# B and C rows side by side in DRAM, four buffers for them, and a new order on every engine

**Profile.** The page is one execution under the profiler, slowest core; times in us unless marked ns, Lnnn a source line. Parts: engine busy times, 40 slices in busy tenths (PEclk is TensorE's granted clock), DMA queues, the critical chain, the costliest instruction groups (busy, mean ns, idle before and its releaser), DMA issues.

```text
span 210.2 us, 4528 instructions; the slowest of 8 cores (204.9 to 210.2 us)
## 1 busy us (share of the span) xinstructions
PE 177.3 (84%) x1548; PEld 134.0 (64%) x1548; DVE 155.7 (74%) x395; ACT 140.0 (67%) x252; POOL 63.3 (30%) x86
## 2 busy tenths in 40 slices
...
GB/s 120 159 82 119 201 127 88 167 166 223 263 251 203 270 357 285 247 16 66 54 188 101 144 135 212 27 163 218 157 186 30 42 75 59 0 5 0 3 16 12
DMA packets 23622, 27.53 MB, mean 131 GB/s; under 512 B 4848, under 2 KB 12920, under 8 KB 23600
## 3 DMA queue, kind: packets, MB, share of 16 engines
...
HBM read 25.62 MB, written 1.61 MB: 130 GB/s over the span
## 4 chain that ended last, share of the span: by engine, by line
PE 66%; DVE 12%; issue 9%; POOL 4%; DMA 3%; SPq 2%; ACTq 2%; ACT 1%; DVEq 0%; POOLq 0%
PE ps L894 18%; PE ps L877 11%; PE ps L816 7%; PE ps L796 5%; PE ps L881 5%; PE ps L652 3%; DVE maxq L1424 3%; PE ps L749 2%; PE ps L646 2%; DMA w2s<-in_w 2%; PE ps L756 2%; POOL probs_all L1220 2%; PE ps L784 2%; PE ps L739 2%; DMA front<-in_front 2%
## 5 line engine op out<-in xcount | busy, mean ns | idle before, releaser
L894 PE MATMUL ps<-w2s,mid 128*128 128x128 f32 x384 | 51.8, 278 | 0.0
L894 PEld LDWEIGHTS ps<-w2s,mid 128*128 128x128 f32 x384 | 47.7, 192 | 2.5 <-issue 1.5
L1250 POOL TENSOR_TENSOR ssm<-ssm 128x512 f32<-128x512 f32 x16 | 26.4, 1653 | 25.5 <-DVE ssm L1506 25.3
L877 PE MATMUL ps<-h2T,w1s 128*128 128x256 f32 x128 | 31.9, 385 | 0.0
L1078 ACT ACTIVATE mid<-ps,rest 128x256 f32<-128x256 f32 x64 | 26.7, 479 | 6.6 <-PE ps L877 4.0
L1022 ACT ACTIVATE probs_all<-ps 128x768 f32<-128x768 f32 (+1 forms) x24 | 20.5, 881 | 9.7 <-PE ps L784 9.6
L1424 DVE TENSOR_REDUCE maxq<-ps 128x2 f32<-128x256 f32 (+3 forms) x32 | 24.5, 811 | 2.1 <-PE ps L749 2.0
L970 ACT ACT_TABLE_LOAD x19 | 24.4, 1283 | 1.6 <-PEq L1694 1.3
L877 PEld LDWEIGHTS ps<-h2T,w1s 128*128 128x128 f32 x128 | 22.3, 190 | 3.6 <-issue 0.7
L1500 DVE TENSOR_TENSOR_SCAN ssm<-ssm,bc_mem 128x512 f32<-128x512 f32 x16 | 21.9, 1372 | 0.1
L816 PE MATMUL ps<-probs_all,v_mem 128*32 128x128 f32 (+1 forms) x384 | 19.2, 334 | 0.6 <-POOL probs_all L1220 0.5
...
## 6 DMA issues: line engine op xcount, KB each, us to landing
...
```

What stands on the lines that cost most here:

```text
L877: ins = nc.tensor.matmul(ps[:, bank, 0:HW], w1s[:, e, tile(n % FT)], h2T[:, half(a)], start=True, stop=True)
L894: ins = nc.tensor.matmul(ps[:, out_bank(l, a, e), tile(i)], mid[:, m + P * i:m + P * (i + 1)], w2s[:, e, ft, :], start=(ft == 0 and i == 0 ...
L1250: nc.gpsimd.tensor_tensor(y, y, h_buf[:, m % SB, :], ALU.add).then_inc(y_added, 1)
```

**Timings so far.**

| | us |
|---|---|
| median of 3 runs | 212.04 |
| lowest and highest | 211.34 and 216.27 |
| the profiled execution's own time | 212.07 |
| its span on core 7, the slowest (cores: 204.9 to 210.2) | 210.2 |
| TensorE matmuls busy | 177.3 (84% of the span) |
| VectorE busy | 155.7 (74%) |
| ScalarE busy | 140.0 (67%) |
| GpSimd busy | 63.3 (30%) |

**Computes.**

```python
# layer 0: s is a selective scan, 16 states for each of 128 channels
xp = x @ Wx.T; Bm, Cm, delta = xp[..., :N], xp[..., N:2 * N], softplus(xp[..., 2 * N:])
h = exp(delta * A) * h + delta * Bm * x        # over 512 tokens
s = (sum over states of h * Cm, plus D * x) @ Wout.T
# layer 0: g is an attention block with 16 heads of 8 (causal), then 8 experts of width 512, top 2
# layer 1: s is attention over 69 fixed offsets with a bias for each, gated; g is 8 experts, top 2
```

**Modification.** The DRAM scratch of B and C is laid out as [state, B or C, token], where it was all B rows and then all C rows. It is written by two stores. A load of state m then reads 1,024 adjacent values for each partition, where it read two runs of 512. There are four buffers for these loads instead of three (4 KB more for each partition). The orders of SyncE, TensorE, ScalarE, GpSimd and VectorE and the choice of PSUM banks are new throughout; the arithmetic is the same. ScalarE's order names a switch of its table 18 times in the lines that change before, and 16 times after. The `gate` steps of layer 1 stand earlier.

```diff
-BC_BUFS = 3
+BC_BUFS = 4
...
     "SP": """
         x:0 x:1 front:1 rows bias:0 rest part:0,0,1,0 part:0,0,1,1 stk:0,1,1,0,0 stk:0,1,1,0,1 stk:0,0,1,0,0
-        stk:0,0,1,0,1 stk:0,0,1,0,2 stk:0,1,1,0,2 part:0,0,1,2 stk:0,1,1,1,0 stk:0,1,1,1,1 bcw stk:0,0,1,1,0
-        stk:0,0,1,1,1 stk:0,0,1,2,0 stk:0,1,1,2,0 bcl:0 bcl:1 bcl:2 weights:0,0 weights:0,1 weights:0,2 weights:0,3
-        weights:0,4 weights:0,5 weights:0,6 bias:6 weights:0,7 bcl:3 bcl:4 bcl:5 bias:7,0 bias:7,1 bias:7,2 bias:7,3
...
+        stk:0,1,1,0,2 stk:0,0,1,0,1 stk:0,0,1,0,2 stk:0,1,1,1,0 part:0,0,1,2 stk:0,0,1,1,0 stk:0,1,1,1,1 bcw
+        stk:0,0,1,1,1 stk:0,0,1,2,0 stk:0,1,1,2,0 bcl:0 bcl:1 bcl:2 bcl:3 weights:0,0 weights:0,1 weights:0,2
+        weights:0,3 weights:0,4 weights:0,5 weights:0,6 weights:0,7 bias:6 bcl:4 bcl:5 bcl:6 bias:7,0 bcl:7 bias:7,1
...
     "PE": """
-        bvec turnhh:0@4 turnhh:1@0 projv:0,0 kproj:0@0 qproj:0 turnx:0 bc@4 projv:0,1 delta@0 bias:5,0@4 bias:5,1@1
-        max:0,0@2 max:0,1@6 max:0,2@0 max:0,3@2 max:0,4@6 turn:0,0,0 max:0,5@0 max:0,6@2 turn:0,0,1 unit:0,0@6
-        unit:0,1@0 turn:0,0,2 max:0,7@2 pv:0,0@4 unit:0,2@0 max:0,8@6 out:0,0,0 unit:0,3@2 unit:0,4@0 unit:0,5@2
...
+        max:0,0@0 max:0,1@6 max:0,2@2 max:0,3@0 max:0,4@6 turn:0,0,0 max:0,5@2 max:0,6@0 turn:0,0,1 unit:0,0@6
+        unit:0,1@2 unit:0,2@6 turn:0,0,2 pv:0,0@4 unit:0,3@2 unit:0,4@0 max:0,7@6 max:0,8@2 pv:0,1@0 unit:0,5@6
+        max:0,9@0 max:0,10@2 turn:0,0,3 max:0,11@6 pv:0,2@4 unit:0,6@0 out:0,0,0 unit:0,7@2 max:0,12@0 out:0,0,1
...
     "ACT": """
         front:0 table:1 pads:0 pads:1 rates turnhh:0 turnhh:1 norm qk:0 turnx:0 part:0,0,0,0 kmid:0 qmid:0 bc
-        part:0,0,0,1 stk:0,1,0,0,0 stk:0,0,0,0,0 stk:0,0,0,0,1 stk:0,0,0,0,2 part:0,0,0,2 stk:0,1,0,1,0 bias:1
...
-        mm1:1,0,0 kmid:1,0 mm1:1,0,1 table:0 rexp:1,0 upd:0,1 table:2 mm1:1,0,2 mm1:1,0,3 mm1:1,0,4 mm1:1,0,5
-        mm1:1,0,6 turnx:1,1 mm1:1,0,7 mm1:1,1,0 table:0 rexp:1,1 exp1:0 exp1:1 qk:1,1 exp1:2 qmid:1,1 kmid:1,1 table:2
-        mm1:1,1,1 mm1:1,1,2 mm1:1,1,3 mm1:1,1,4 mm1:1,1,5 table:0 exp1:3 tp:0 exp1:4 table:2 mm1:1,1,6 tp:2 mm1:1,1,7
-        upd:1,0 gate:0 osb:1,0,0 gate:1 table:0 exp1:5 osb:1,0,1 exp1:6 tp:4 exp1:7 tp:6 exp1:8 osb:1,0,2 exp1:9
...
+        part:0,0,0,1 stk:0,0,0,0,0 stk:0,0,0,0,1 part:0,0,0,2 stk:0,0,0,0,2 stk:0,1,0,0,0 stk:0,0,0,1,0 bias:1
+        stk:0,1,0,0,1 stk:0,0,0,1,1 stk:0,0,0,2,0 bias:3 delta stk:0,1,0,2,0 stk:0,1,0,1,0 stk:0,1,0,0,2 stk:0,1,0,1,1
...
+        mm1:1,0,0 kmid:1,0 mm1:1,0,1 mm1:1,0,2 mm1:1,0,3 mm1:1,0,4 mm1:1,0,5 table:0 rexp:1,0 table:2 mm1:1,0,6
+        mm1:1,0,7 turnx:1,1 gate:0 qk:1,1 qmid:1,1 gate:1 kmid:1,1 mm1:1,1,0 mm1:1,1,1 mm1:1,1,2 table:0 rexp:1,1
+        exp1:0 exp1:1 exp1:2 tp:0 table:2 mm1:1,1,3 mm1:1,1,4 mm1:1,1,5 upd:1,0 mm1:1,1,6 tp:2 mm1:1,1,7 osb:1,0,0
+        table:0 exp1:3 exp1:4 exp1:5 exp1:6 tp:4 osb:1,0,1 exp1:7 tp:6 exp1:8 osb:1,0,2 exp1:9 tp:8 exp1:10 exp1:11
...
         scr_parts1 = nc.dram_tensor("scr_parts1", [HALVES, 3, P, HW + P], BF16).ap()
-        scr_bc = nc.dram_tensor("scr_bc", [2 * N, T], F32).ap()
+        scr_bc = nc.dram_tensor("scr_bc", [N, 2, T], F32).ap()
...
 
                 def rows_out():
                     sync.wait_ge(bc_ready, 1)
-                    sync.dma_start(scr_bc, bc_rows).then_inc(bc_written, 16)
+                    for i in range(2):
+                        sync.dma_start(scr_bc[:, i, :], bc_rows[i * N:(i + 1) * N]).then_inc(bc_written, 16)
 
                 def rows_in(m):
 
-                    sync.wait_ge(bc_written, 16)
+                    sync.wait_ge(bc_written, 32)
                     if m >= BC_BUFS:
                         sync.wait_ge(c_used, m - BC_BUFS + 1)
-                    row = bass.AP(tensor=scr_bc.tensor, offset=m * T, ap=[[0, P], [N * T, 2], [1, T]])
-                    sync.dma_start(bc_buf[:, m % BC_BUFS], row).then_inc(bc_loaded[m % BC_BUFS], 16)
+                    rows = scr_bc[m].rearrange("s t -> (s t)").partition_broadcast(P)
+                    sync.dma_start(bc_buf[:, m % BC_BUFS].rearrange("p s t -> p (s t)"), rows)\
+                       .then_inc(bc_loaded[m % BC_BUFS], 16)
...
                     if m == SB - 1:
-                        act.wait_ge(bc_written, 16)
+                        act.wait_ge(bc_written, 32)
```

More of the change, by code:

```diff
@@ L37 @@
         x:0 x:1 front:1 rows bias:0 rest part:0,0,1,0 part:0,0,1,1 stk:0,1,1,0,0 stk:0,1,1,0,1 stk:0,0,1,0,0
-        stk:0,0,1,0,1 stk:0,0,1,0,2 stk:0,1,1,0,2 part:0,0,1,2 stk:0,1,1,1,0 stk:0,1,1,1,1 bcw stk:0,0,1,1,0
-        stk:0,0,1,1,1 stk:0,0,1,2,0 stk:0,1,1,2,0 bcl:0 bcl:1 bcl:2 weights:0,0 weights:0,1 weights:0,2 weights:0,3
-        weights:0,4 weights:0,5 weights:0,6 bias:6 weights:0,7 bcl:3 bcl:4 bcl:5 bias:7,0 bias:7,1 bias:7,2 bias:7,3
-        bcl:6 bcl:7 bcl:8 bcl:9 bcl:10 bcl:11 bcl:12 bcl:13 bcl:14 bcl:15 weights:1,0 weights:1,1 weights:1,2
@@ L42 @@
[L42 to L46, removed]
@@ L47 @@
-        stk:1,1,1,2,0 store:0 store:1
+        stk:0,1,1,0,2 stk:0,0,1,0,1 stk:0,0,1,0,2 stk:0,1,1,1,0 part:0,0,1,2 stk:0,0,1,1,0 stk:0,1,1,1,1 bcw
+        stk:0,0,1,1,1 stk:0,0,1,2,0 stk:0,1,1,2,0 bcl:0 bcl:1 bcl:2 bcl:3 weights:0,0 weights:0,1 weights:0,2
+        weights:0,3 weights:0,4 weights:0,5 weights:0,6 weights:0,7 bias:6 bcl:4 bcl:5 bcl:6 bias:7,0 bcl:7 bias:7,1
+        bias:7,2 bias:7,3 bcl:8 bcl:9 bcl:10 bcl:11 bcl:12 bcl:13 bcl:14 bcl:15 weights:1,0 weights:1,1 weights:1,2
+        weights:1,3 weights:1,4 weights:1,5 weights:1,6 weights:1,7 part:1,0,0,0 part:1,0,0,1 part:1,0,0,2
@@ new lines @@
+        part:1,0,1,0 part:1,0,1,1 part:1,0,1,2 stk:1,0,0,0,0 stk:1,0,0,0,1 stk:1,0,0,0,2 stk:1,0,1,0,0 stk:1,0,1,0,1
+        stk:1,0,1,1,0 stk:1,0,1,1,1 stk:1,0,1,0,2 stk:1,0,1,2,0 stk:1,0,0,1,0 stk:1,0,0,1,1 stk:1,0,0,2,0 part:1,1,0,0
+        part:1,1,1,0 part:1,1,0,1 part:1,1,1,1 part:1,1,1,2 stk:1,1,0,0,0 stk:1,1,0,0,1 part:1,1,0,2 stk:1,1,1,0,0
+        stk:1,1,1,0,1 stk:1,1,1,1,0 stk:1,1,0,2,0 stk:1,1,1,1,1 stk:1,1,1,0,2 stk:1,1,0,0,2 stk:1,1,0,1,0
+        stk:1,1,0,1,1 stk:1,1,1,2,0 store:0 store:1
@@ L48 @@
     """,
     "PE": """
-        bvec turnhh:0@4 turnhh:1@0 projv:0,0 kproj:0@0 qproj:0 turnx:0 bc@4 projv:0,1 delta@0 bias:5,0@4 bias:5,1@1
-        max:0,0@2 max:0,1@6 max:0,2@0 max:0,3@2 max:0,4@6 turn:0,0,0 max:0,5@0 max:0,6@2 turn:0,0,1 unit:0,0@6
-        unit:0,1@0 turn:0,0,2 max:0,7@2 pv:0,0@4 unit:0,2@0 max:0,8@6 out:0,0,0 unit:0,3@2 unit:0,4@0 unit:0,5@2
-        pv:0,1@4 max:0,9@0 pv:0,2@2 turn:0,0,3 max:0,10@6 max:0,11@2 out:0,0,1 unit:0,6@0 unit:0,7@6 out:0,0,2
-        max:0,12@0 max:0,13@2 pv:0,3@4 max:0,14@6 max:0,15@0 turn:0,1,0 max:0,16@2 max:0,17@6 out:0,0,3 unit:0,8@0
@@ L55 @@
[L55 to L84, removed]
@@ L85 @@
-        tp:9@6 mm2:1,1,25 mm2:1,1,26 mm2:1,1,27 max:1,12@0 pv:1,3@2 pv:1,4@3 max:1,13@6 mm2:1,1,28@4 tp:10@0 out:1,0,3
-        max:1,14@2 mm2:1,1,29 tp:11@6 flatT:1,0 tp:12@0 mm2:1,1,30 mm2:1,1,31 max:1,15@2 pv:1,5@6 out:1,1,0 tp:13@0
-        tp:14@2 out:1,1,1 tp:15@6 attout:1,0 pv:1,6@4 pv:1,7@0 out:1,1,2 out:1,1,3 flatT:1,1 attout:1,1
+        bvec turnhh:0@4 turnhh:1@0 projv:0,0 kproj:0@0 qproj:0 turnx:0 bc@4 delta@2 projv:0,1 bias:5,0@4 bias:5,1@3
+        max:0,0@0 max:0,1@6 max:0,2@2 max:0,3@0 max:0,4@6 turn:0,0,0 max:0,5@2 max:0,6@0 turn:0,0,1 unit:0,0@6
@@ new lines @@
+        unit:0,1@2 unit:0,2@6 turn:0,0,2 pv:0,0@4 unit:0,3@2 unit:0,4@0 max:0,7@6 max:0,8@2 pv:0,1@0 unit:0,5@6
+        max:0,9@0 max:0,10@2 turn:0,0,3 max:0,11@6 pv:0,2@4 unit:0,6@0 out:0,0,0 unit:0,7@2 max:0,12@0 out:0,0,1
+        pv:0,3@4 max:0,13@2 turn:0,1,0 max:0,14@6 max:0,15@0 out:0,0,2 max:0,16@2 unit:0,8@6 out:0,0,3 unit:0,9@0
+        max:0,17@6 turn:0,1,1 max:0,18@2 unit:0,10@0 pv:0,4@4 flatT:0,0 max:0,19@0 unit:0,11@2 attout:0,0 max:0,20@6
+        unit:0,12@2 unit:0,13@0 pv:0,5 max:0,21@2 turn:0,1,2 max:0,22@0 unit:0,14@6 pv:0,6@4 turnh:0 unit:0,15@2
@@ new lines @@
+        max:0,23@6 unit:0,16@0 route:0,0 unit:0,17@2 unit:0,18@6 unit:0,19@0 pv:0,7 pv:0,8@2 turn:0,1,3 mm1:0,0,0@3
+        mm1:0,0,1@4 mm1:0,0,2@0 mm1:0,0,3@1 pv:0,9 wT:0 mm1:0,0,4@6 mm2:0,0,0@3 mm1:0,0,5@7 b2:0 mm1:0,0,6@4
+        mm1:0,0,7@0 mm1:0,0,8@1 mm1:0,0,9@4 mm1:0,0,10@0 unit:0,20@6 mm2:0,0,1 mm2:0,0,2 mm2:0,0,3 out:0,1,0
+        mm2:0,0,4@1 mm2:0,0,5 mm2:0,0,6 mm2:0,0,7 mm1:0,0,11@2 out:0,1,1 mm1:0,0,12@3 mm1:0,0,13@6 mm1:0,0,14@1
+        mm1:0,0,15@4 mm1:0,0,16@0 mm1:0,0,17@7 out:0,1,2 mm1:0,0,18@1 mm2:0,0,8@4 mm2:0,0,9 mm2:0,0,10 unit:0,21@0
@@ new lines @@
+        unit:0,22@2 mm2:0,0,11 mm2:0,0,12@6 mm2:0,0,13 mm2:0,0,14 mm2:0,0,15 pv:0,10@4 unit:0,23@0 mm1:0,0,19@2
+        mm2:0,0,16@3 mm1:0,0,20@6 mm1:0,0,21@7 mm1:0,0,22@0 pv:0,11 mm1:0,0,23@1 mm1:0,0,24@2 out:0,1,3 mm2:0,0,17
+        mm1:0,0,25@4 flatT:0,1 mm1:0,0,26@2 mm2:0,0,18 attout:0,1 mm1:0,0,27@4 mm1:0,0,28@2 mm2:0,0,19 mm2:0,0,20@0
+        mm2:0,0,21 mm2:0,0,22 mm2:0,0,23 mm1:0,0,29@1 mm1:0,0,30@4 mm2:0,0,24@2 mm2:0,0,25 turnh:1 mm2:0,0,26
```

(64 more changed lines are left out.)

32 lines of the change are left out of this document (16 added, 16 removed).

**Predicted.** The prediction took TensorE to bound the kernel from 76 us on, with VectorE also holding the pace from 48 to 63 us. Terms of -1.4, -1.0, 0 and 0 us gave 212.0 - 2.4 = 209.6 us, range 206.6 to 212.4 us.

**After the run.**

| | before | changed |
|---|---|---|
| median of 4 runs each, us | 213.06 (211.34 to 216.27) | 205.96 (205.68 to 206.00) |
| spans of the eight cores in the profiled execution, us | 204.9 to 210.2 | 201.1 to 204.2 |

The kernel before has a fourth run here, 214.09 us.

What follows compares the result with a forecast made beforehand.

Steps and rivals of the forecast that it cites:

- TensorE bounds the kernel from 76 us on: From 76 us: TensorE busy for 68.32 of 69 us, so a new order buys little there.
- The stop of 6.61 us ahead of the first maxima of the second half: Before the second query half's first row maxima: TensorE idle 6.61 us; needs all its head-stack loads, sharing DMA with B, C.
- Two units moved ahead of the stop: Score units 3 and 4, at 0.7 us each, fill part of TensorE's 6.61 us stop: -1.4 us on the path.
- The layout brings 1.0 us: Loads of B and C: one 4 KB piece for two of 2 KB, with a fourth buffer starting a load earlier: -1.0 us.
- Two table loads fewer on ScalarE: ScalarE: two of 19 table loads go, 1.28 us each, but ScalarE doesn't bound the stage that follows: 0.
- The new order of the last 45 us: Last 45 us of the kernel: reordered with no clear gain: 0.
- The danger, a fourth load that delays the head stacks: Fourth row load (512 KB) delays ScalarE's last head-stack loads; stop grows some 2 us, kernel 214.0 us; slower by over 2%: 0.06.

**Why the prediction was wrong.**

The main cause of the measured outcome is the DRAM layout, and in it one number: for each partition, the two 2 KB runs of a load, row m of B and row m of C, lay exactly 32 KB apart, and such loads were slow. The layout alone took the kernel to 0.974 of its time, the orders with the fourth buffer alone to 0.998, and all together to 0.969. Moving the rows of C by 2,304 bytes, with all else the same, took it from a median of 216.8 us to 212.1 us. The slow loads held up small loads that shared the DMA engines with them, the head stacks of the second half of the tokens, and TensorE stood still for these: the last one landed 18.6 us after its issue, at about 47.6 us, and the stop ended at 47.69 us.

Point by point:

- *TensorE bounds the kernel from 76 us on.* It did: it was busy for 68.32 of 69 us up to 145 us before and is for 68.81 of 69 us now. With the layout alone, 6.2 us were won ahead of it and 4.7 us of them reached the end.
- *The stop of 6.61 us ahead of the first maxima of the second half waits for head stacks, whose loads share the DMA engines with the loads of B and C.* That was right. With the layout alone, and no step moved, the longest stack load fell from 18.6 to 9.1 us on the slowest core, and the stop disappeared.
- *Two units moved ahead of the stop fill 1.4 us of it.* The prediction read 0.33 us as the time of two score matmuls; they write the unit's mask, and four score matmuls follow. The chain of the changed kernel has 0.32 and 0.27 us for the two, so two units are 1.2 us. With the orders and the fourth buffer alone the kernel took 0.998 of its time (0.993 to 1.003): 0.4 us less, with an interval from 0.6 us more to 1.5 us less. So 1.4 us isn't excluded, but it isn't what the middle says. TensorE's steps were indeed there; on the slowest core the path went over to VectorE, which waited for a load of B and C that landed 16.72 us after its issue.
- *The layout brings 1.0 us, by one 4 KB piece in place of two of 2 KB.* This is the step that failed, in size and in reason. It brought 2.6%, 5.5 us of 212 (3.4 to 7.6 us by its interval). The count took the 4.6 us for which VectorE waited on these loads as the ceiling of what faster loads can give. It left out what those loads did to the other traffic of the engines, the head stacks' loads: their wait stood in the same prediction, as a gap to be filled by other work and not as one that a faster neighbour would remove. The reason was wrong as well: with 2 KB pieces whose starts lie 2.25 KB apart the kernel kept a ratio of 0.974, and with pieces of 2 KB exactly 32 KB apart, all else as in the changed kernel, it was at 0.991.
- *Two table loads fewer on ScalarE bring nothing.* There are 17 for 19. No run tried them alone, but all of the orders and the fourth buffer together moved the time by 0.2% with the old layout.
- *The new order of the last 45 us brings nothing.* No run tried this alone either. It is within the same 0.2%, and with the new layout and four buffers the old orders gave 0.971 for 0.969.
- *The danger, a fourth load that delays the head stacks.* It goes out ahead of the weights, and with the new layout the stacks still come in time, as TensorE's 6.89 us of 7 in the 41 to 48 us window show on all cores. With the old layout and the new orders it went out ahead of the weights too, and the longest stack load of a core was 4.7 to 16.2 us, for 12.8 to 18.6 before: a delay by the fourth load isn't seen, though the order of the stack loads had changed as well.

The hint stood in the trace of before: from 28 to 41 us DMA was 94% busy at 105 GB/s, and from 48 to 63 us 98% busy at 250 GB/s. In the first of these stretches three loads of B and C, 512 KB each, were under way, with a median of 14.4 us to their landing.
